# Second edge pass of a graph kernel: visit numbers from packed table entries and running registers

## The edit

VectorE rewrites the table once, ahead of the first edge pass: entry i of row 0 holds the limits of units 2i and 2i+1 (first block and end, five bits each), entry t of row 2 holds the lengths (end less first) of units 4t+1 to 4t+4. GpSimd and VectorE load one word of row 0 for two units, ScalarE and TensorE one word of row 2 for four units. The number of visits before a unit is no longer in the word they read: each engine keeps it in a register and adds each unit's length or limits to it. The loops of ScalarE and TensorE take four units per turn instead of two. TensorE computes the semaphore values of the next `layer2_rows` ahead of `sum_edges`, apart from the first of a turn, and `sum_edges` no longer waits on `low_ready` (the wait on `agg_ready` for the one-hot rows, which VectorE writes after the low part, stays). The last wait of VectorE uses the register too.

```diff
+        def in_word(eng, word, at, least, most):
+            return nc.s_assert_within(eng.snap((word >> at) & 31), least, most, skip_runtime_bounds_check_because=known)
+        def visits_before(eng, total):
+            return nc.s_assert_within(eng.snap(total & 16383), 0, VISIT0 + NB * NU, ...)
+        def word_of(eng, row, i):
+            return eng.value_load(unit_tab[0:1, row, ds(i, 1)], min_val=0, max_val=2 ** 20 - 1)
+        def of_unit(eng, word, s):
+            return in_word(eng, word, 10 * s, 0, NB - 1), in_word(eng, word, 10 * s + 5, 1, NB)
...
# GpSimd (VectorE's one_hot_rows changes in the same way)
+                        word = word_of(pool, 0, i)
                         for s in range(2):
-                            first, end, before = unit(pool, 2 * i + s)
+                            first, end = of_unit(pool, word, s)
+                            before = visits_before(pool, pool.snap(added) - first)
+                            pool.reg_add(added, before, end)
...
# ScalarE
-            def take_sums(i, s):
-                first, end, before = unit(act, 2 * i + s)
-                with act.Fori(first, end) as b:
+            def take_sums(n):
+                before = visits_before(act, act.snap(taken))
+                act.reg_add(taken, taken, n)
+                with act.Fori(0, n) as b:
...
-            with act.Fori(1, NU // 2 - 1) as i:
+            def both_slots(t, half, word):
+                i = 2 * t + half + 1
                 relu2(i, 0)
-                take_sums(i + -1, 1)
+                if not half:
+                    word = word_of(act, 2, t)
+                take_sums(in_word(act, word, 10 * half, 1, NB))
                 seed_again(i, 0)
                 relu2(i, 1)
-                take_sums(i, 0)
+                take_sums(in_word(act, word, 10 * half + 5, 1, NB))
                 seed_again(i, 1)
...
+            with act.Fori(0, NU // 4 - 1) as t:
+                word = both_slots(t, 0, None)
+                both_slots(t, 1, word)
...
# VectorE, the table: seven operations
+            do(v.scalar_tensor_tensor(unit_tab[:, 2, :], unit_tab[:, 1, :], 32.0, unit_tab[:, 0, :], ALU.mult, ALU.add))
+            do(v.tensor_tensor(unit_tab[:, 1, :], unit_tab[:, 1, :], unit_tab[:, 0, :], ALU.subtract))
...
# TensorE
+            def layer_waits(i, s):
+                if isinstance(i, int):
+                    return 16 * i + 16, 2 * i + s + 1
+                return pe.snap(16 * i + 16), pe.snap(2 * i + s + 1)
...
-                pe.wait_ge(r1_loaded[s], 16 * i + 16)
-                pe.wait_ge(S["seeded"], 2 * i + s + 1)
+                pe.wait_ge(r1_loaded[s], loaded_at)
+                pe.wait_ge(S["seeded"], seeded_at)
...
-            def sum_edges(i, s):
-                first, end, before = unit(pe, 2 * i + s)
-                hold("pe", pe, S["low_ready"], 2 * i + s + 1)
-                with pe.Fori(first, end) as b:
+            def sum_edges(i, s, n):
+                before = visits_before(pe, pe.snap(summed))
+                pe.reg_add(summed, summed, n)
+                with pe.Fori(0, n) as b:
...
-            with pe.Fori(1, NU // 2) as i:
-                layer2_rows(i, 0)
-                sum_edges(i + -1, 1)
-                layer2_rows(i, 1)
-                sum_edges(i, 0)
+            with pe.Fori(0, NU // 4) as q:
+                for half in range(2):
+                    i = 2 * q + half + 1
+                    if not half:
+                        here = layer_waits(i, 0)
+                    layer2_rows(0, *here)
+                    if not half:
+                        word = word_of(pe, 2, q)
+                    here = layer_waits(i, 1)
+                    sum_edges(i + -1, 1, in_word(pe, word, 10 * half, 1, NB))
+                    layer2_rows(1, *here)
+                    if not half:
+                        here = layer_waits(i + 1, 0)
+                    sum_edges(i, 0, in_word(pe, word, 10 * half + 5, 1, NB))
```

More of the change, by code:

```diff
@@ L397, in window @@
             return first, end, before
+        known = "five bits of a word that VectorE makes of limits in this range"
+        def in_word(eng, word, at, least, most):
+            return nc.s_assert_within(eng.snap((word >> at) & 31), least, most, skip_runtime_bounds_check_because=known)
+        def visits_before(eng, total):
+            return nc.s_assert_within(eng.snap(total & 16383), 0, VISIT0 + NB * NU,
+                                      skip_runtime_bounds_check_because="a sum of the lengths of units, each at most NB")
+        def word_of(eng, row, i):
+            return eng.value_load(unit_tab[0:1, row, ds(i, 1)], min_val=0, max_val=2 ** 20 - 1)
+        def of_unit(eng, word, s):
+            return in_word(eng, word, 10 * s, 0, NB - 1), in_word(eng, word, 10 * s + 5, 1, NB)
         def node_bank(side, b):
@@ L891, in _ @@
                     pool.sem_inc(S["agg_added"], VISIT0)
+                    added = pool.alloc_register("visits_added")
+                    pool.reg_mov(added, VISIT0)
                     def add_sums(i):
+                        word = word_of(pool, 0, i)
                         for s in range(2):
-                            first, end, before = unit(pool, 2 * i + s)
+                            first, end = of_unit(pool, word, s)
+                            before = visits_before(pool, pool.snap(added) - first)
+                            pool.reg_add(added, before, end)
                             with pool.Fori(first, end) as b:
@@ L1112, in relu2 @@
                     fetch_r1(i + 1, s)
-            def take_sums(i, s):
-                first, end, before = unit(act, 2 * i + s)
-                with act.Fori(first, end) as b:
+            taken = act.alloc_register("visits_taken")
+            act.reg_mov(taken, VISIT0)
+            def take_sums(n):
+                before = visits_before(act, act.snap(taken))
+                act.reg_add(taken, taken, n)
+                with act.Fori(0, n) as b:
                     act.wait_ge(S["agg_added"], before + b)
@@ L1120, in take_sums, with one_unit @@
                     a.activation(visit_sum[:, :], bank(4, P), ACT.Copy).then_inc(S["agg_taken"], 1)
+            def one_unit(g):
+                first, end, before = unit(act, g)
+                return nc.s_assert_within(act.snap(end - first), 1, NB, skip_runtime_bounds_check_because=known)
             act.sem_inc(S["agg_taken"], VISIT0)
@@ L1125, in _ @@
             relu2(0, 1)
-            take_sums(0, 0)
+            take_sums(one_unit(0))
             seed_again(0, 1)
-            with act.Fori(1, NU // 2 - 1) as i:
+            def both_slots(t, half, word):
+                i = 2 * t + half + 1
                 relu2(i, 0)
-                take_sums(i + -1, 1)
+                if not half:
+                    word = word_of(act, 2, t)
+                take_sums(in_word(act, word, 10 * half, 1, NB))
                 seed_again(i, 0)
                 relu2(i, 1)
-                take_sums(i, 0)
+                take_sums(in_word(act, word, 10 * half + 5, 1, NB))
                 seed_again(i, 1)
+                return word
+            with act.Fori(0, NU // 4 - 1) as t:
+                word = both_slots(t, 0, None)
+                both_slots(t, 1, word)
+            word = both_slots(NU // 4 - 1, 0, None)
             relu2(NU // 2 - 1, 0, False)
-            take_sums(NU // 2 - 2, 1)
+            take_sums(in_word(act, word, 10, 1, NB))
             relu2(NU // 2 - 1, 1, False)
-            take_sums(NU // 2 - 1, 0)
-            take_sums(NU // 2 - 1, 1)
+            take_sums(in_word(act, word, 15, 1, NB))
+            take_sums(one_unit(NU - 1))
             norm_act(act)
@@ L1438, in weighed_sum @@
                                           accum_out=vec[:, to:to + 1]))
+            do(v.scalar_tensor_tensor(unit_tab[:, 2, :], unit_tab[:, 1, :], 32.0, unit_tab[:, 0, :], ALU.mult, ALU.add))
+            do(v.tensor_tensor(unit_tab[:, 1, :], unit_tab[:, 1, :], unit_tab[:, 0, :], ALU.subtract))
+            both = unit_tab[:, 2, :].rearrange("p (i s) -> p i s", s=2)
+            do(v.scalar_tensor_tensor(unit_tab[:, 0, 0:NU // 2].rearrange("p (i o) -> p i o", o=1), both[:, :, 1:2], 1024.0,
+                                      both[:, :, 0:1], ALU.mult, ALU.add))
+            fours = unit_tab[:, 1, 1:NU - 1].rearrange("p (t k) -> p t k", k=4)
+            packed = unit_tab[:, 2, 0:NU // 4].rearrange("p (t o) -> p t o", o=1)
+            do(v.scalar_tensor_tensor(packed, fours[:, :, 3:4], 32.0, fours[:, :, 2:3], ALU.mult, ALU.add))
+            for k in (1, 0):
+                do(v.scalar_tensor_tensor(packed, packed, 32.0, fours[:, :, k:k + 1], ALU.mult, ALU.add))
             dve.wait_ge(S["deg_psum"], 1)
@@ L1528, in _ @@
             dve.sem_inc(S["agg_ready"], VISIT0)
+            shown = dve.alloc_register("visits_shown")
+            dve.reg_mov(shown, VISIT0)
             def low_part(i, s):
```

(42 more changed lines are left out.)

## The program it belongs to

```python
def _L0_gnn_ref(x, edge_index, W1, b1, g1, be1, W2, b2, g2, be2):
    src, dst = (edge_index[0], edge_index[1])
    edge_features = jnp.concatenate([x[src], x[dst]], axis=1)
    h = edge_features @ W1.T + b1
    h = jax.nn.relu(_batchnorm(h, g1, be1))
    h = h @ W2.T + b2
    edge_updates = jax.nn.relu(_batchnorm(h, g2, be2))
    x_out = jax.ops.segment_sum(edge_updates, dst, num_segments=x.shape[0])
    return x_out
```

## Baseline

| | |
|---|---|
| median of three runs | 4162.92 us |
| profiled execution, its own time | 4158.93 us |
| span of the profile | 4157.3 us |
| PE busy over the span | 3405.6 us, 82% |
| DVE, ACT, POOL busy over the span | 2768.4, 1590.5, 1047.6 us |
| second edge pass | from 1496 to 1953 us |
| PE busy from 1500 to 1950 us | 341.49 of 450 us |
| DVE, ACT, POOL busy in the same 450 us | 258.81, 222.37, 100.39 us |
| granted TensorE clock in the same 450 us | 0.98 |
| DMA share in the same 450 us | 0.71, at 206 GB/s |
| load of `r_in`, 512 KB, issue to landing | median 3.9 us |
| SyncE waits on the units' count, 1500 to 1950 us | 219.9 us, 24 times |

### Profiler output for the unedited kernel

The page is one execution under the profiler, slowest core; times in us unless marked ns, Lnnn a source line. Parts: engine busy times, 40 slices in busy tenths (PEclk is TensorE's granted clock), DMA queues, the critical chain, the costliest instruction groups (busy, mean ns, idle before and its releaser), DMA issues. The chain is left out here.

```text
span 4157.3 us, 85411 instructions
## 1 busy us (share of the span) xinstructions
PE 3405.6 (82%) x20244; PEld 1671.3 (40%) x20359; DVE 2768.4 (67%) x3753; ACT 1590.5 (38%) x2188; POOL 1047.6 (25%) x1132
## 2 busy tenths in 40 slices
PE   3777777777889967777989996699799989989996
PEld 1333333333444456666545554233322233332223
DVE  6887766623666655565122215799799989989995
ACT  2134455521222245543102111221198841118883
POOL 2877774566666312221000001000100000000000
PEclk8989899878999999999999998899899999999998
DMA  2245665667777667676646774411154431103343
GB/s 61 91 163 192 211 223 193 213 224 244 251 250 236 210 222 212 204 205 192 237 158 222 252 254 118 120 55 55 38 144 121 131 96 55 58 25 128 110 131 69
DMA packets 359411, 662.48 MB, mean 159 GB/s; under 512 B 134549, under 2 KB 221715, under 8 KB 358545
## 3 DMA queue, kind: packets, MB, share of 16 engines
q1 hardware_dynamic: 236288, 360.99, 27.4%
q10 hardware_dynamic: 97940, 248.84, 17.5%
q0 software_dynamic: 25088, 51.43, 4.7%
HBM read 428.22 MB, written 208.17 MB: 153 GB/s over the span
## 5 line engine op out<-in xcount | busy, mean ns | idle before, releaser
L817 POOL DMA_INDIRECT gat<-a_table,gidx x592 | 678.6, 1146 | 240.1 <-issue 138.4
L1697 DVE SCALAR_TENSOR_TENSOR pw<-ex,c_full 128x1564 f32<-128x1564 f32 x400 | 680.8, 1780 | 35.3 <-ACT ex L1235 30.7
L1235 ACT ACTIVATE ex<-psum 128x782 f32<-128x782 f32 x800 | 610.3, 826 | 77.2 <-PE psum L2117 61.0
L1659 DVE CUSTOM_DVE_ANT_0 masked<-psum,masks 128x1784 bf16<-128x1784 f32 x320 | 552.3, 1784 | 64.5 <-ACT masks L1208 43.4
L1746 PE MATMUL psum<-one_src,one_dst 128*128 x1968 | 420.2, 354 | 204.4 <-DVE one_dst L1394 117.4
L1392 DVE TENSOR_SCALAR one_src<-iota_sub,src_low 128x800 f16 x984 | 381.7, 429 | 196.8 <-PE psum L1746 115.0
L2126 PE MATMUL psum<-pw,vaug 128*32 128x391 f32 x3200 | 348.7, 508 | 29.8 <-DVE pw L1697 9.4
L1746 PEld LDWEIGHTS psum<-one_src,one_dst 128*128 x1968 | 189.7, 101 | 419.7 <-issue 336.0
L1208 ACT ACTIVATE masks<-masks,far 128x3128 bf16<-128x3128 bf16 x40 | 115.5, 2900 | 424.8 <-DMA masks<-ct_parts 424.8
L1058 ACT ACTIVATE r<-psum,vec 128x1024 f32<-128x1024 f32 x98 | 118.1, 1205 | 368.4 <-PE psum L1897 365.0
L1533 DVE SCALAR_TENSOR_TENSOR u<-psum,u 128x1024 f16<-128x1024 f32 x98 | 120.0, 1224 | 200.3 <-ACT u L1109 200.2
(11 more groups left out here) (350 smaller groups left out, 4842.9 us busy)
## 6 DMA issues: line engine op xcount, KB each, us to landing
c_full<-c_whole SPq DMA_DIRECT2D x80, 977.5 KB, 5.1
r_edges<-r ACTq DMA_DIRECT2D x98, 512.0 KB
r_in<-r_edges ACTq DMA_DIRECT2D x98, 512.0 KB, 3.9
c_ring<-ct_parts SPq DMA_DIRECT2D x100, 480.0 KB, 4.4
c_whole<-c_sum ACTq DMA_DIRECT2D x100, 400.0 KB
a_edges<-gat SPq DMA_DIRECT2D x148, 256.0 KB
a_in<-a_edges ACTq DMA_DIRECT2D x74, 512.0 KB, 4.3
c_ring<-ct_parts SPq DMA_DIRECT2D x100, 320.0 KB, 3.6
```

The source lines that it names most:

```text
L817: g.indirect_dma_start(to, None, a_table, bass.IndirectOffsetOnAxis(ap=gidx[:, s, k:k + 1], axis=0)).then_inc(landed, 16)
L1235: a.activation(ex[:, step_slot(n // 2), (n % 2) * 2 * CW:(n % 2 + 1) * 2 * CW].rearrange("p (h t) -> p h t", h=2), psum[:, o:o + 2 * BANK] ...
L1659: v.tensor_tensor_reduce(out=masked[:, n % 2, 0:count * width].rearrange("p (c t) -> p c t", c=count), in0=psum[:, first * BANK:(first + c ...
L1697: v.scalar_tensor_tensor(pw[:, step_slot(k), :].rearrange("p (h t) -> p h t", h=HQ), ex[:, step_slot(k), :].rearrange("p (h t) -> p h t", ...
```

## Expected

TensorE was taken to set the second edge pass's pace, busy 341 of 450 us. Of at most 44 us in gaps, 22 us over 98 units were expected, table operations costing about 1 us: 4141 us, range 4122 to 4160 us.

## On the chip

New time over old: 0.9861, so faster.

The changed kernel takes 4107.52 us (4105.13 to 4115.55, four runs) against 4166.55 us for the kernel before (4158.9 to 4170.48, four runs): a ratio of 0.9861, 95% interval 0.984 to 0.9881. That is 59 us off, where 22 us were forecast. The range of the prediction ended at 4122 us.

The account below looks back on a forecast made before the run.

Parts of the forecast that it names:

- At most 44 us could go: Second edge pass, TensorE's issue gaps: some 32 of 42.6 us before sums and 12 of 24.0 us before layer 2 could close.
- A unit with one visit gains some 0.3 us: Second edge pass: one-visit units gain some 0.3 us, two-visit units less; 22 us over 98 units.
- a ring of low part, seed and relu: VectorE and ScalarE, unit to unit: low part 1.23, seed 1.03, next relu 1.02 us in sequence, 3.3 us plus 0.1 us signals.
- The floor of 3.45 us: Second edge pass: the least distance from one unit to the next, about 3.45 us, against 3.7 to 4.3 us before.
- The 25.0 us in which a second visit waits for ScalarE's copy stay.: TensorE in the second edge pass: 25.0 us of waits for ScalarE's copy before second visits would remain unchanged.
- The load as the price of the lookup: TensorE before the sums: the table's load alone takes 0.30 us of a typical gap of 0.45 us.
- Halving the loop turns, "about 12 of 24.0 us": TensorE's gaps before layer 2: half as many loop turns should take about 12 of 24.0 us.
- Loads of the hidden rows: Second edge pass: they land 3.9 us after issue with about 0.4 us slack, so some waits appear, within the range.
- The table's operations, about 1 us: Rewriting the table: seven small operations were to cost about 1 us.
- The way to slower: All sequencers: masking, shifting and running sums cost 0.1 us more per unit, 98 units, 4173 us; slower by over 0.3%: chance 0.06.

## Afterwards

### Why the prediction was wrong

The direction and the mechanism were right, and the size was not: 22 us were forecast, 59 us came. The main cause of the gain is that TensorE's sequencer needed 2.36 us between layer 2 and a unit's first sums, longer than the 1.86 us of layer 2's weight loads that it could hide behind, and that the change cuts this to 1.03 us and halves the loop turns: TensorE's part of the change alone took 42.9 us off. With eight waits that are always met, 1.2 us of sequencer work, put back into each unit's path of the changed kernel and no lookup, its pass became 37.9 us longer again. ScalarE's part, by which its copy of a unit's sums is no longer late, took another 12.3 us when it was put in alone.

- **"At most 44 us could go" from the gaps put down to issue.** For these gaps this was close. All idle time before first sums and before layer 2 went from 81.2 to 39.4 us, 42 us less. It was no upper bound for the whole, since second visits and the matmuls' own time gave more.
- **"A unit with one visit gains some 0.3 us": the step that failed.** The prediction set a ring of low part, seed and relu at about 3.45 us against a present distance of 3.7 to 4.3 us, took 0.3 us per unit with one visit and less for those with two, 22 us in all. It thereby used the low end of its own span of distances as the typical one. Measured from layer 2 to the next layer 2, 72 one-visit units took 4.11 us on average before: 34 of them 3.7 to 3.8 us, 21 about 4.1 us, 17 from 4.3 to 5.5 us. They take 3.51 us now and gained 0.59 us each, 43 us. The 23 two-visit units took 6.46 us and gained no less, 0.57 us each, 13 us. Together that is the 56 us of the pass.
- **The floor of 3.45 us.** That the new average of 3.51 us lies so near it is partly luck. The ring that was named closes at 3.26 us, and 27 of 97 distances between low parts stand at it; beside it is a ring over two units (relu, low part, one-hot rows, sums, layer 2) of 7.1 us, 3.55 us per unit, which the prediction did not have. With the one-hot rows written ahead of the low part, which opens this second ring, the kernel took 4110.8 us and was no faster; TensorE then waited 14.6 us for the loads of the hidden rows, where it had waited 1.3 us.
- **"The 25.0 us in which a second visit waits for ScalarE's copy stay."** They did not. All gaps before second visits went from 28.0 to 20.4 us, because part of each was ScalarE's own lookup, 1.5 us of sequencer work that, in the unit read, ended 0.6 us after the sums had. With TensorE alone changed these gaps grew to 33.2 us. The two parts of the change simply add: the other engines' part takes 15.1 us off the pass when it is alone and 14.9 us on top of TensorE's. A wait that names an engine was read as that engine's copy time, 0.28 us, when much of it was what the sequencer did ahead of it.
- **Slow loads were not seen.** The prediction took the table's load at its median, 0.30 us, though the same row showed a longest of 1654 ns. Seventeen of the 98 loads on TensorE were slow, each of them shortly after a store of the transposed counts. With the transposes and stores kept out of the pass the old kernel's pass was 16.5 us shorter and the new one's 1.0 us, so some 15.5 of the 56 us come from no longer being open to these stalls, by one profiled execution of each.
- **The load as the price of the lookup.** The sum began from the load's 0.30 us. With a load for every unit put back and the rest kept, the kernel took 4110.55 us, within the noise of the 4107.52 us of the change, and with the dropped wait put back 4107.35 us. With four dummy waits (0.6 us) added before each unit's sums the pass lost 4.5 us, with eight (1.2 us) 37.9 us. No piece has a price of its own; what counts is by how much all of them together stand out over their cover. In such a sum the total path has to be set against its cover before any piece is taken off.
- **Halving the loop turns, "about 12 of 24.0 us".** The gaps before layer 2 lost 11.9 us in the whole change. The loop of four put alone into the old kernel gave 14.2 us; of the gaps it closed 7.9 us before layer 2 and 10.5 us before the sums.
- **Loads of the hidden rows.** They were foreseen as waits that would appear. There are 1.3 us of them in the new kernel between 1500 and 1890 us, and 14.6 us once the order of VectorE's work was changed, so they are the next wall and not this one.
- **The table's operations, about 1 us.** They are six and not seven, and VectorE was busy with them for 1.3 us, from 849.4 to 850.9 us. What that does to the whole time can't be told from the spread of the runs.
- **The way to slower** (masks, shifts and running sums cost more than the load that they replace) did not come: the new path has ten steps instead of seventeen.

Open: how the 42.9 us of TensorE's part divide between fewer turns, the shorter path and the wait values computed ahead is known only for the turns (14.2 us). Of the 56.1 us of the pass 6.7 us are not idle time: the groups of layer 2 are recorded 4.9 us shorter in all (209.3 to 204.4 us) and the sums 1.8 us. Most of the 4.9 us is the granted clock: six layer-2 groups ran in part at its lower level before and three do now. Ahead of each of the six TensorE had been idle for 1.2 to 1.7 us, done one group of sums and been idle for another 0.55 to 0.65 us. That the change spared three of these falls by closing such gaps is likely and was not tested.

### What to carry to other kernels

Register work that stands between two groups of matmuls is free as long as its whole path, counted from start to start, fits behind the first group, and what stands out beyond that costs time, here 0.6 to 0.7 us for each us: add up the path, compare it with the cover, and shorten it until it fits and no further. Take the mean distance over the whole stage, stalls among it, and not the low end of a clean stretch, when a floor is set against it, and look for rings that go over two units as well as over one. Where a wait names another engine, look at what that engine's sequencer did just before, because a table lookup there is part of the wait.

### What was unexpected in the hardware

- A register operation is reported with 0.036 us on TensorE's sequencer and the next starts 0.097 us after it; on ScalarE's it is 0.038 us and about 0.064 us.
- A register load from SBUF takes 0.30 us, but up to 1.65 us on TensorE and 1.59 us on VectorE in the same moments. On TensorE 17 of 98 were over 0.5 us with the transposed counts being stored, all begun 0.8 to 1.5 us after the issue of a store of 800 KB, and none of 98 without the transposes and stores. With a load for every unit in the new kernel 13 were slow, 8 us above the usual in all, and the pass was only 3.7 us longer.
- Adding 0.6 us of sequencer work to each unit cost 4.5 us over the pass, adding another 0.6 us cost 33 us.
- After two idle gaps of 1.59 and 0.55 us with 1.17 us of matmuls between them the granted clock fell to its lower level (1.2 GHz) for 3.4 us, and the layer-2 group in it took 3.52 us instead of 2.05. It fell so six times in the old pass before 1940 us.
